# RWKV-6 time mixing beside a quantised MLP on eight cores: MLP scales spread by TensorE, loads by first use, three steps of each stage in another order

## The chip, the cores and the metric

The kernel runs on all 8 cores of one Trainium2 chip. Each core takes 2 of the 16 sequences and runs the same program; the cores do not talk to each other. The metric is device time in microseconds of the slowest core. Engines are named as in the profile: PE is TensorE (PEld its weight loads), DVE VectorE, ACT ScalarE, POOL GpSimd, SP the engine whose queue issues most transfers.

## What is computed

Input x is (16, 512, 256) in float32. It is layer-normed, and two branches of the normed input are added to it: time mixing with a decaying state per head (16 heads of 16), and an MLP with quantised weights and its own layer norm.

```python
xn = layernorm(x)
# time mixing: xs is xn shifted by one token
xx  = shift(xn) - xn
m   = tanh((xn + xx * maa_x) @ maa_w1)               # 5 parts of 32
xf  = xn + xx * (maa_f + m[f] @ maa_w2[f])           # f in w, k, v, r, g
r, k, v, g = xr @ W_r, xk @ W_k, xv @ W_v, silu(xg @ W_g)
w   = exp(-exp(decay + tanh(xw @ decay_w1) @ decay_w2))
y_t = r_t @ (S + u * k_t v_t);  S = S * w_t + k_t v_t
att = (groupnorm_per_head(y) * ln_gamma + ln_beta) * g @ W_o
# MLP, 256 -> 1024 -> 256, groups of 128 rows
w1  = (fc1_q - 128) * fc1_scales    # int32, one scale per group and column
w2  = (fc2_q - 128) * fc2_scales
mlp = xn + 0.5 * (silu(h @ w1 + b1) @ w2 + b2)   # h = layernorm(xn) * gamma + beta
out = x + att + mlp
```

## The kernel before

A core's 1024 tokens are cut into 4 units of 256 tokens, 0 to 3; units 0 and 1 are one sequence, 2 and 3 the other. Channels lie on the 128 partitions in two halves. The program is written out by hand: each engine has one list of steps, run strictly in that order, and semaphores tie the lists together. So an instruction that waits holds all that stands behind it on its engine.

A unit goes through these steps. `normalise` and `xn` put the normed tokens on the partitions; `shift` and `mix_rank` (VectorE) build the shifted input, `rank` (TensorE) its low-rank product, `mixes` and `mix_g` the five mixes, of which ScalarE's `mix` adds the bias (line 843) and VectorE's `scale_mix` multiplies by xx (line 1167). For units 0 and 1 VectorE's `add_early` adds xn; for later units a transfer of POOL does. `project` makes v, k, r and g, `decay_rank` and `decay_out` the decay. VectorE's `levels` combines pairs, fours and eights of tokens, TensorE's `scores` and VectorE's `inside_first` and `inside_last` do what lies within a block of 8 tokens; `inside_first` makes products p1, p2 and p4 from the PSUM tiles sc0, sc1 and sc2. Across blocks, `rises` (TensorE) makes each block's addition to the state, ScalarE's `odd_rises` and VectorE's `even_rises` lay it out, ScalarE's `grows` spreads the decay, `scan` runs the state, `times_r` multiplies it by r in four groups of 128x2048 (line 1290) and TensorE's `sum_y` adds them up in PSUM, where `y_out` fetches them. Group norm: `squares`, `group_var`, `inverse`, `deviation` (the square root, on ScalarE, line 940), `group_rstd`, `group_norm`, `gate`. MLP: `second_norm`, `z` and `split_z` prepare the input in two parts, `mlp_in` makes fc0, fc2, fc4 and fc6 of a unit, each drained by ScalarE's `mlp_silu` (line 965); `output` multiplies by fc2 and W_o, and `add_out` adds the result.

The main loop has stages s = 1 and 2. In each, unit s is in its state and MLP steps, n = s + 1 in its mixes and projections, and q = s - 1 in its group norm and output. Unit 0 and the first half of unit 1 run ahead of the loop; unit 3's state steps stand behind it.

PSUM: all tiles but y's sums lie in a ring of 7 banks. The function `tiles()` lists them in the order in which TensorE fills them; a tile may be filled when the tile 7 places ahead of it has been drained, by ScalarE or, for the names in `BY_VECTOR`, by VectorE.

MLP weights: fc1's integers and its 2 x 1024 scales, spread over 128 partitions by the transfer (1 MB written), land in two buffers. ScalarE subtracts 128 (`centre`, line 954), VectorE multiplies by the scales (`scale_fc1`), ScalarE rounds to the fast matmul format (line 1005), and VectorE subtracts to get the low part (`split_fc1`, line 1130); `mlp_in` uses both parts. fc2 goes through `centre` and `scale_fc2` (line 1136); its scales are loaded into the buffer of fc1 once that is free (`fc_ready`).

Loads are issued by SP in a fixed order, ahead of everything else; fc2's integers follow when the first low-rank product is done.

ScalarE's functions live in table sets; a change of set shows in the trace as ACT_TABLE_LOAD.

## Time and profile before

| | |
|---|---|
| median of 3 runs | 216.03 us (215.63 to 216.22) |
| the profiled execution | 215.49 us |
| its span, slowest core | 213.7 us (all cores 207.8 to 213.7) |
| TensorE busy | 182.2 us, 85% |
| VectorE busy | 154.0 us, 72% |
| ScalarE busy | 124.6 us, 58% |
| GpSimd busy | 26.7 us, 12% |
| mean granted TensorE clock, slowest core | 0.936 |

The span runs from the first to the last instruction of the core; the executed time is 1.8 us longer. Busy TensorE is not TensorE at its peak: at the lower clock a 128x256 matmul of the MLP follows the one before after 0.21 us, at the higher after 0.12. So the table tells which engine has little slack, and not where the time goes; for that the timelines are read, place by place.

### The profile page before, as it was taken

The numbers are of one execution on the slowest core, as the hardware profiler recorded it, in microseconds if no ns is written. First come the engines' busy times: TensorE is split into PE (matmuls) and PEld (weight loads), VectorE is DVE, ScalarE is ACT, GpSimd is POOL, SyncE is SP. The second block draws the span as 40 slices with busy tenths as digits, with TensorE's granted clock in tenths as the row PEclk, the third lists the DMA queues.
The fourth block names the chain that finished last, engine by engine and source line by source line (L and its number), as shares of the span: only waits on it lengthen the run. The fifth ranks groups of instructions, "written<-read, shape, count | busy, mean of one in ns | idle before, by whom it ended". The sixth has DMA issues, their size and how long they took to land. (4 is left out here: it accounts for less than half of the span.)

```text
span 213.7 us, 4042 instructions; the slowest of 8 cores (207.8 to 213.7 us)
## 1 busy us (share of the span) xinstructions
PE 182.2 (85%) x1602; PEld 135.8 (64%) x1602; DVE 154.0 (72%) x261; ACT 124.6 (58%) x239; POOL 26.7 (12%) x65
## 2 busy tenths in 40 slices
PE   7665999929769794988699999939899999699993
PEld 6334667717537653768367777738468878676882
DVE  3395499599999959606999928619998369994512
ACT  2337497995946376878278145993294179940400
POOL 2588100000000000632000000622000000000000
PEclk9978799996979999559999999997999999999999
DMA  4999500013000000292100010393000010000101
GB/s 94 242 344 308 156 5 0 2 55 144 0 3 0 0 3 0 43 157 34 20 0 2 3 49 2 53 147 52 0 0 0 0 52 3 3 0 0 51 2 49
DMA packets 8979, 11.09 MB, mean 52 GB/s; under 512 B 928, under 2 KB 8448, under 8 KB 8704
## 3 DMA queue, kind: packets, MB, share of 16 engines
q1 hardware_dynamic: 6240, 8.21, 12.5%
q0 software_dynamic: 2720, 2.62, 8.6%
q8 instruction: 13, 0.21, 0.5%
q14 instruction: 6, 0.05, 0.1%
...
## 5 line engine op out<-in xcount | busy, mean ns | idle before, releaser
L1290 DVE TENSOR_TENSOR z_buf<-start,rk 128x2048 f32<-128x2048 f32 x16 | 36.2, 2285 | 0.1
L641 PE MATMUL ring<-fc_sb,y 128*128 128x256 f32 x128 | 29.2, 381 | 0.0
L1167 DVE TENSOR_TENSOR mixed<-mixed,xx 128x512 f32<-128x512 f32 x20 | 13.4, 689 | 20.1 <-ACT mixed L843 20.1
L461 PE MATMUL ring<-hT_hi,fc_hi 128*128 128x256 f32 x64 | 21.5, 336 | 6.9 <-ACT y L965 6.9
L641 PEld LDWEIGHTS ring<-fc_sb,y 128*128 128x128 f32 x128 | 24.0, 190 | 3.9 <-issue 0.8
L433 POOL DMA_DIRECT2D mixed<-xnT x10 | 12.4, 1829 | 111.2 <-DVE mixed L1167 111.2
L461 PEld LDWEIGHTS ring<-hT_hi,fc_hi 128*128 128x128 f32 x64 | 14.1, 220 | 11.1 <-ACT y L965 8.8
L461 PE MATMUL ring<-hT_hi,fc_lo 128*128 128x256 f32 x64 | 20.0, 312 | 0.0
L612 PE MATMUL y_ps<-z_buf,gather 128*32 128x256 f32 x256 | 16.7, 384 | 3.8 <-DVE z_buf L1290 3.8
L461 PE MATMUL ring<-hT_lo,fc_hi 128*128 128x256 f32 x64 | 19.9, 311 | 0.0
L965 ACT ACTIVATE y<-ring,vec 128x256 f32<-128x256 f32 x32 | 13.2, 477 | 8.9 <-PE ring L461 8.8
L843 ACT ACTIVATE mixed<-ring,vec 128x256 f32<-128x256 f32 x40 | 15.4, 496 | 4.1 <-PE ring L502 3.4
L461 PE MATMUL ring<-xxx,w_sb 128*128 128x256 f32 (+1 forms) x32 | 9.6, 437 | 5.6 <-DVE xxx L1160 5.6
L461 PEld LDWEIGHTS ring<-hT_lo,fc_hi 128*128 128x128 f32 x64 | 14.1, 221 | 0.0
L461 PEld LDWEIGHTS ring<-hT_hi,fc_lo 128*128 128x128 f32 x64 | 14.0, 219 | 0.0
L612 PEld LDWEIGHTS y_ps<-z_buf,gather 128*32 128x32 f32 x256 | 6.9, 109 | 11.1 <-DVE z_buf L1290 4.9
L461 PE MATMUL ring<-mixed,wv_sb 128*128 128x256 f32 x32 | 9.0, 432 | 2.4 <-DVE mixed L1172 2.4
L461 PEld LDWEIGHTS ring<-xxx,w_sb 128*128 128x128 f32 (+1 forms) x32 | 4.5, 157 | 9.1 <-issue 4.7
L584 PE MATMUL ring<-vx,kt_sb 32*32 32x128 f32 x512 | 9.3, 342 | 1.1 <-DVE p L1231 0.7
L899 ACT ACTIVATE vx<-ring,here 128x512 f32<-128x512 f32 x16 | 9.8, 717 | 0.6 <-PE ring L567 0.6
L1280 DVE TENSOR_TENSOR_SCAN start<-grow,start 128x1056 f32<-128x1056 f32 x4 | 9.4, 2357 | 0.4
L584 PEld LDWEIGHTS ring<-vx,kt_sb 32*32 32x32 f32 x512 | 7.3, 117 | 3.4 <-ACT hT_hi L828 1.2
...
## 6 DMA issues: line engine op xcount, KB each, us to landing
...
y<-fc_s SPq DMA_DIRECT2D x2, 1024.0 KB, 8.8
y<-fc_q SPq DMA_DIRECT2D x1, 1024.0 KB, 9.9
fc_sb<-fc_q SPq DMA_DIRECT2D x1, 1024.0 KB, 11.8
...
x_sb<-x SPq DMA_DIRECT2D x1, 512.0 KB, 7.5
...
```

What stands on the lines that cost most here:

```text
L433: nc.gpsimd.dma_start(mixed[f][:, :, :], xnT[:, :, tok(n, 1)], accum_op=ALU.add).then_inc(mix_added[f], 16)
L461: last = nc.tensor.matmul(ring[0:rows, AT[name, u] % RING, part], w, m, start=start, stop=stop)
L584: last = nc.tensor.matmul(to, kt_sb[tokens, t, keys], vx[tokens, :, t, keys], start=True, stop=True)
L612: last = nc.tensor.matmul(y_ps[rows, g // 2], gather[:, k], z[:, i * 2 + lo, a], start=(k == 0), stop=(k == STRIPES - 1))
L641: nc.tensor.matmul(out, y1[q % 2][:, f, t * P:(t + 1) * P], fc2_sb[:, f], start=(f == 0), stop=False)
L843: last = activation(mixed[f][:, a], pair(TILE_OF[f], n)[:, a], ACT.Identity, bias=vec[:, k:k + 1])
L899: last = activation(vx[:, i].rearrange("p t c -> p (t c)"), bank("vt", u), ACT.Copy, scale=here[:, i:i + 1])
L965: last = activation(y1[u % 2][:, f + k], pair(f"fc{f}", u)[:, k], ACT.Silu, bias=vec[:, FC1B + f + k:FC1B + f + k + 1])
L1167: tt(m, m, xx[:, :, :], ALU.mult).then_inc(mix_scaled, 1)
L1280: nc.vector.tensor_tensor_scan(s, grow[:, :, :].rearrange("p l i -> p (l i)"), s, 0.0, ALU.mult, ALU.add).then_inc(scan_done, 1)
L1290: tt(z_of(u, g)[:, :, :, :], start[:, g * lanes:(g + 1) * lanes, 0:BLOCKS].unsqueeze(3).to_broadcast([P, lanes, BLOCKS, STEP]), rk[u % 2][ ...
```

## The change

1. **fc1's scales.** One transfer brings the 2048 scales as one row to one partition. `spread_scales` (TensorE, behind `mixes(0)`) multiplies a column of ones with it, four matmuls of 512 columns, so that four new ring tiles scale0 to scale3 hold the scales on all partitions. `scale_fc1` becomes four fused operations on VectorE, one per tile: integer minus 128, times scale. ScalarE's two `centre` go.
2. **Loads.** The order is by first use: the second part of x ahead of W_v, fc1's integers ahead of W_r and W_g, the third part of x last. fc2's scales have a buffer of their own and are loaded behind W_o.
3. **Ahead of the loop**, VectorE and ScalarE: `shift(0)` and `mix_rank(0)` ahead of `moments(1)`; `scale_fc1` between mixes R and G of unit 0; the rounding right behind mix G, `split_fc1` ahead of `levels(0)`; `split_z`, `shift(2)` and `mix_rank(2)` ahead of `inside_last(0)`; `levels(1)` and `split_z(1)` ahead of the last two `times_r(0)`; `y_out(0)` and `squares(0)` into stage 1; `scale_fc2` into stage 1, behind the gate. TensorE runs `mlp_in(0, 2)` ahead of `sum_y(0, 0)`, and the last two `sum_y(0)` behind `scores(1)` and the transposes of unit 1.
4. **In each stage:** TensorE runs `group_var(q)` behind `mix_g(n)` (it was ahead of `mixes(n)`) and `group_rstd(q)` behind `project(n, K_)` (ahead of `project(n, V_)`). ScalarE runs `mlp_silu(s, 0)` and mix G ahead of `odd_rises` and `grows`, and `deviation(q)` behind `values(n)`. VectorE runs `inverse(q)` between the mixes R and G, and `group_norm(q)` behind all four `times_r`. For the last unit `deviation` stands behind all four `mlp_silu`.

The core of the diff:

```diff
+SCALES = [f"scale{k}" for k in range(CT * F // BANK)]
 # tiles(), the order in the ring
-    order += ... of(0, *MIXES[:-1], "v", "td", "mg", "k", "dw", "r")
+    order += ... of(0, *MIXES[:-1], *SCALES, "v", "td", "mg", "k", "dw", "r")
 # for each s
-        order += of(s, "kt", "vt") + of(q, "var") + of(n, *MIXES[:-1]) + of(s, FCS[0]) + of(n, "mg") + of(s, *RISES)
+        order += of(s, "kt", "vt") + of(n, *MIXES[:-1]) + of(s, FCS[0]) + of(n, "mg") + of(q, "var") + of(s, *RISES)
-        order += of(s, FCS[3]) + of(q, "rstd") + of(n, "v", "td", "k", "dw", "r", "g") + of(q, *OUTS) + of(n, "z")
+        order += of(s, FCS[3]) + of(n, "v", "td", "k") + of(q, "rstd") + of(n, "dw", "r", "g") + of(q, *OUTS) + of(n, "z")
 # TensorE
+            def spread_scales():
+                pe.wait_ge(scales_loaded, 16)
+                pe.wait_ge(consts_ready, 1)
+                for k, name in enumerate(SCALES):
+                    fill(name, 0, [(slice(0, BANK), ones_row[:], sc1_row[:, k * BANK:(k + 1) * BANK], True, True)])
 # ScalarE
             mix(0, G_)
-            centre(fc1_loaded, 32, fc1, fc1_centred)
+            drained(act, SCALES[-1], 0)
+            activation(fc1_hi[:, :, :].rearrange("p a n -> p (a n)"), fc1, ACT.Copy).then_inc(fc1_rounded, 1)
 # VectorE
             def scale_fc1():
-                dve.wait_ge(fc1_centred, 1)
-                tt(fc1, fc1, sc1, ALU.mult).then_inc(fc1_scaled, 1)
+                dve.wait_ge(fc1_loaded, 16)
+                for k, name in enumerate(SCALES):
+                    dve.wait_ge(tile_filled, after(name, 0))
+                    w = fc1[:, k * BANK:(k + 1) * BANK]
+                    nc.vector.scalar_tensor_tensor(w, w.bitcast(I32), -128.0, bank(name, 0), ALU.add, ALU.mult
+                                                   ).then_inc(dve_drained, 1)
             def scale_fc2():
-                tt(fc2, fc2, sc2, ALU.mult).then_inc(fc2_ready, 1)
+                nc.vector.scalar_tensor_tensor(fc2, fc2.bitcast(I32), -128.0, sc2[:], ALU.add, ALU.mult).then_inc(fc2_ready, 1)
 # SP
-                sp.dma_start(wp_sb[0][:], rows(w_proj[0])).then_inc(proj_loaded[0], 16)
+                sp.dma_start(sc1_row, fc1_s.rearrange("a n -> (a n)").unsqueeze(0)).then_inc(scales_loaded, 16)
                 load_x(1)
-                load_x(2)
+                sp.dma_start(wp_sb[0][:], rows(w_proj[0])).then_inc(proj_loaded[0], 16)
...
+                load_x(2)
```

VectorE while it prepares units 0 and 1, before: mixed3 and mixed4 are the mixes R and G, y1_1 holds fc1's weights, y1_0 the spread scales.

```order
L1167 TENSOR_TENSOR mixed3<-mixed3,xx 128x512
L1172 TENSOR_TENSOR mixed3<-mixed3,xnT 128x512
L1167 TENSOR_TENSOR mixed4<-mixed4,xx 128x512
L1172 TENSOR_TENSOR mixed4<-mixed4,xnT 128x512
L1113 TENSOR_TENSOR xx<-xnT 128x512
L1160 SCALAR_TENSOR_TENSOR xxx<-xx,vec,xnT 128x256 x2
L1124 TENSOR_TENSOR y1_1<-y1_1,y1_0 128x2048
L1260 MEMSET start 128x32
```

After; `ring` is the PSUM ring with the scale tiles:

```order
L1171 TENSOR_TENSOR mixed3<-mixed3,xx 128x512
L1176 TENSOR_TENSOR mixed3<-mixed3,xnT 128x512
L1128 SCALAR_TENSOR_TENSOR y1_1<-y1_1,ring 128x512 x4
L1171 TENSOR_TENSOR mixed4<-mixed4,xx 128x512
L1176 TENSOR_TENSOR mixed4<-mixed4,xnT 128x512
L1114 TENSOR_TENSOR xx<-xnT 128x512
L1164 SCALAR_TENSOR_TENSOR xxx<-xx,vec,xnT 128x256 x2
L1135 TENSOR_TENSOR fc1_lo<-y1_1,fc1_hi 128x2048
L1264 MEMSET start 128x32
```

The scale operations now stand between mixes R and G, and the split into the low part (fc1_lo), which stood behind the mixes of unit 1, has the place of the old multiplication.

VectorE at the end of unit 0, before: z_buf is the output of `times_r`, fc2_sb the weights of fc2, y_sb0 that of unit 0, hT_lo that of `split_z`.

```order
L1290 TENSOR_TENSOR z_buf0<-start,rk0 128x2048
L1136 TENSOR_TENSOR fc2_sb<-fc2_sb,y1_1 128x2048
L1262 COPY start<-start 128x32
L1299 TENSOR_TENSOR y_sb0<-y_sb0,y_ps 128x512
L1120 TENSOR_TENSOR hT_lo<-hT,hT_hi 128x512
L1224 TENSOR_TENSOR y_sb1<-ring,v_sb1 128x512
L1225 TENSOR_TENSOR p1<-ring,v_sb1 128x256
L1228 TENSOR_TENSOR p2<-ring,v_sb1 128x512
L1231 TENSOR_TENSOR p4<-ring,v_sb1 128x1024
```

After:

```order
L1121 TENSOR_TENSOR hT_lo<-hT,hT_hi 128x512
L1294 TENSOR_TENSOR z_buf2<-start,rk0 128x2048
L1294 TENSOR_TENSOR z_buf0<-start,rk0 128x2048
L1266 COPY start<-start 128x32
L1228 TENSOR_TENSOR y_sb1<-ring,v_sb1 128x512
L1229 TENSOR_TENSOR p1<-ring,v_sb1 128x256
L1232 TENSOR_TENSOR p2<-ring,v_sb1 128x512
L1235 TENSOR_TENSOR p4<-ring,v_sb1 128x1024
L1240 TENSOR_TENSOR y_sb1<-y_sb1,p1 128x256
L1303 TENSOR_TENSOR y_sb0<-y_sb0,y_ps 128x512
```

The scaling of fc2 is gone from here, and y_sb0 is fetched behind the products p1, p2 and p4 of unit 1.

ScalarE in stage 1, before: vx are the values by token, rstd_wide the square root, start that of `odd_rises`, y_1 that of `mlp_silu`, y_sq that of `squares`, v_sb that of `values`.

```order
L899 ACTIVATE vx<-ring,here 128x512 x4
L843 ACTIVATE mixed<-ring,vec 128x256 x8
L940 ACT_TABLE_LOAD
L940 ACTIVATE rstd_wide<-var_inv 128x256
L915 ACTIVATE start<-ring,parity 128x32x2x4 x4
L907 ACTIVATE grow<-d 128x32x32
L965 ACT_TABLE_LOAD
L965 ACTIVATE y_1<-ring,vec 128x256 x2
L843 ACTIVATE mixed<-ring,vec 128x256 x2
L965 ACTIVATE y_1<-ring,vec 128x256 x4
```

After:

```order
L938 ACTIVATE y_sq<-y_sb 128x512
L852 ACTIVATE mixed<-ring,vec 128x256 x8
L967 ACTIVATE y_1<-ring,vec 128x256 x2
L852 ACTIVATE mixed<-ring,vec 128x256 x2
L924 ACTIVATE start<-ring,parity 128x32x2x4 x4
L916 ACTIVATE grow<-d 128x32x32
L967 ACTIVATE y_1<-ring,vec 128x256 x4
L827 ACTIVATE xnT<-ring 128x2x256
L967 ACTIVATE y_1<-ring,vec 128x256 x2
L875 ACTIVATE v_sb<-ring 128x512
L949 ACT_TABLE_LOAD
L949 ACTIVATE rstd_wide<-var_inv 128x256
```

The first silu stands ahead of `odd_rises`, the root comes behind all silu of the stage.

## Rows read from the trace of the kernel before

**Rows 1.** Table of waits, whole program: engine, tile, line, releaser: total us, times, longest

```profile
PE ring L461 <- ACT y L965: 6.9, 3, 3.4
...
PE ring L461 <- DVE xxx L1160: 5.6, 2, 3.1
```

**Rows 2.** Timeline of VectorE: start us, us, line, operation, count [idle before <- releaser]

```profile
18.52 0.72 DVE L1167 TENSOR_TENSOR mixed<-mixed,xx 128x512 f32<-128x512 f32 x1 [2.32 <-ACT mixed L843]
...
26.62 0.69 DVE L1167 TENSOR_TENSOR mixed<-mixed,xx 128x512 f32<-128x512 f32 x1 [2.68 <-ACT mixed L843]
...
42.53 2.29 DVE L1130 TENSOR_TENSOR fc_lo<-y,fc_hi 128x2048 fp32r<-128x2048 f32 x1 [2.36 <-ACT fc_hi L1005]
...
72.75 2.28 DVE L1290 TENSOR_TENSOR z_buf<-start,rk 128x2048 f32<-128x2048 f32 x1
74.96 2.29 DVE L1136 TENSOR_TENSOR fc_sb<-fc_sb,y 128x2048 f32<-128x2048 f32 x1
...
77.25 0.68 DVE L1299 TENSOR_TENSOR y_sb<-y_sb,y_ps 128x512 f32<-128x512 f32 x1
...
82.59 1.22 DVE L1231 TENSOR_TENSOR p<-ring,v_sb 128x1024 f32<-128x1024 f32 x1
```

**Rows 3.** Timeline of TensorE, same columns

```profile
20.02 3.27 PE L461 MATMUL ring<-mixed,wv_sb 128*128 128x256 f32 x8 [2.40 <-DVE mixed L1172]
...
83.95 1.15 PE L502 MATMUL ring<-m_sb,w_sb 32*128 32x256 f32 x16 [2.83 <-DVE p L1231]
...
97.05 0.39 PE L461 MATMUL ring<-hT_hi,fc_hi 128*128 128x256 f32 x1 [1.80 <-ACT y L965]
...
100.78 1.89 PE L461 MATMUL ring<-mixed,wv_sb 128*128 128x256 f32 x8
...
105.34 1.07 PE L612 MATMUL y_ps<-z_buf,gather 128*32 128x256 f32 x16 [1.67 <-DVE z_buf L1290]
...
131.66 1.15 PE L502 MATMUL ring<-m_sb,w_sb 32*128 32x256 f32 x16
...
135.72 1.89 PE L584 MATMUL ring<-vx,kt_sb 32*32 32x128 f32 x128 [0.23 <-ACT mixed L843]
...
142.69 0.39 PE L461 MATMUL ring<-hT_hi,fc_hi 128*128 128x256 f32 x1 [3.45 <-ACT y L965]
...
150.99 1.07 PE L612 MATMUL y_ps<-z_buf,gather 128*32 128x256 f32 x16 [0.72 <-DVE z_buf L1290]
...
174.57 0.96 PE L625 MATMUL ring<-head_mean,y_sq 128*128 128x16 f32 x8
...
185.36 0.38 PE L634 MATMUL ring<-ident,rstd_wide 128*128 128x128 f32 x2
```

**Rows 4.** Windows: busy us, count by engine; granted clock; DMA share; GB/s

```profile
85.40:96.60 11.20, 9.85 (x156) 7.87 (x154) 3.60 (x8) 8.70 (x18) 5.12 (x4) 0.54 0.66 95
...
143.40:146.80 3.40, 3.40 (x19) 3.40 (x18) 3.31 (x10) 1.53 (x4) 1.20 (x1) 0.51 0.28 41
```

**Rows 5.** Timeline of ScalarE, columns as in rows 2

```profile
88.13 1.28 ACT L940 ACT_TABLE_LOAD   x1
89.42 0.42 ACT L940 ACTIVATE rstd_wide<-var_inv 128x256 f32<-128x256 f32 x1
...
133.26 3.04 ACT L843 ACTIVATE mixed<-ring,vec 128x256 f32<-128x256 f32 x8
...
182.94 1.57 ACT L965 ACTIVATE y<-ring,vec 128x256 f32<-128x256 f32 x4
184.38 1.71 ACT L948 ACTIVATE mixed<-g_sb,vec 128x256 f32<-128x256 f32 x4
```

**Rows 6.** DMA issues: transfer, queue, count, KB each, median us from issue to landing

```profile
y<-fc_q SPq DMA_DIRECT2D x1, 1024.0 KB, 9.9
...
x_sb<-x SPq DMA_DIRECT2D x1, 512.0 KB, 7.5
```

**Rows 7.** Timeline of SP's queue: start us and us of the issue

```profile
8.89 0.62 SPq L362 DMA_DIRECT2D y<-fc_s  x1
```

More of the change, by code:

```diff
@@ L81, in tiles @@
     s, q = last, last - 1
-    order += of(s, "kt", "vt") + of(q, "var") + of(s, FCS[0], *RISES, *FCS[1:]) + of(q, "rstd")
+    order += of(s, "kt", "vt", FCS[0]) + of(q, "var") + of(s, *RISES, *FCS[1:]) + of(q, "rstd")
     return order + of(q, *OUTS) + of(s, "var", "rstd")
@@ L193, in time_mix_and_mlp @@
         idle = fc2_sb[:, 0]
-        sc1 = y1[0][:, :, :].rearrange("p f t -> p (f t)")
+        sc1_row = y1[0][0:1, :, :].rearrange("p f t -> p (f t)")
         fc1 = y1[1][:, :, :].rearrange("p f t -> p (f t)")
-        sc2 = fc1
         gate_gain, gate_bias = mixed[V_], mixed[W_]
@@ L730, in _ @@
                 values_by_token(s)
-                group_var(q)
+                if s == 1:
+                    sum_y(q, GROUPS - 1)
                 mixes(n)
@@ L734, in _ @@
                 mix_g(n)
+                group_var(q)
                 rises(s)
@@ L949, in gate_affine @@
                 last.then_inc(gates_ready, 1)
-            def centre(loaded, count, weights, centred):
-                act.wait_ge(loaded, count)
-                activation(weights, weights.bitcast(I32), ACT.Copy, bias=-128.0).then_inc(centred, 1)
             def mlp_silu(u, f):
@@ L1003, in _ @@
             xn(2)
-            act.wait_ge(fc1_scaled, 1)
-            activation(fc1_hi[:, :, :].rearrange("p a n -> p (a n)"), fc1, ACT.Copy).then_inc(fc1_rounded, 1)
             keys_by_token(0)
@@ L1367, in _ @@
             nc.vector.tensor_scalar(head_mean[:], head_mean[:], 1.0 / K, None, ALU.mult).then_inc(head_mean_ready, 1)
-            moments(1)
             shift(0)
             mix_rank(0)
+            moments(1)
             centre_wv()
             moments(2)
-            for f in MIX_ORDER:
+            for f in MIX_ORDER[:-1]:
                 scale_mix(0, f)
                 add_early(0, f)
+            scale_fc1()
+            scale_mix(0, G_)
+            add_early(0, G_)
             shift(1)
             mix_rank(1)
-            scale_fc1()
+            split_fc1()
             carry_over(0)
@@ L1389, in _ @@
                 add_early(1, f)
+            split_z(0)
+            shift(2)
+            mix_rank(2)
             inside_last(0)
@@ L1392, in _ @@
             scan(0)
-            split_z(0)
-            shift(2)
-            mix_rank(2)
             times_r(0, 0)
             times_r(0, 1)
+            levels(1)
+            split_z(1)
             times_r(0, 2)
-            levels(1)
             times_r(0, GROUPS - 1)
-            scale_fc2()
             carry_over(1)
-            y_out(0)
-            split_z(1)
             for s in range(1, UNITS - 1):
@@ L1407, in _ @@
                 inside_first(s)
+                if s == 1:
+                    y_out(q)
+                inside_last(s)
+                for f in MIX_ORDER[:-1]:
+                    scale_mix(n, f)
                 inverse(q)
-                inside_last(s)
-                for f in MIX_ORDER:
-                    scale_mix(n, f)
+                scale_mix(n, G_)
                 even_rises(s)
                 scan(s)
-                times_r(s, 0)
-                times_r(s, 1)
+                for g in range(GROUPS):
+                    times_r(s, g)
                 group_norm(q)
-                times_r(s, 2)
                 gate(q)
-                times_r(s, 3)
                 carry_over(s + 1)
+                if s == 1:
+                    scale_fc2()
                 if n + 1 < UNITS:
```

59 lines of the change are left out of this document (27 added, 32 removed).

## The prediction

> **What bounds the kernel now.** I read the table of waits first, then the timelines of VectorE, TensorE and ScalarE in order of time, then the windows that give TensorE's granted clock. The waits [rows 1] show TensorE held by two engines: 6.9 us in three places by ScalarE's silu of the MLP (line 965), 5.6 us in the first third by VectorE's shifted input. The timelines say where. Until about 84 us TensorE follows VectorE, which is itself held twice: 2.68 us for mix G of unit 0 and 2.36 us for the rounded MLP weights, which it then splits in 2.29 us [rows 2]. At 83.95 us TensorE starts the mixes of unit 2 after 2.83 us of waiting for a PSUM bank that VectorE's p4 product holds [rows 3]. From there TensorE has little slack but three kinds of holes: 1.80 us at 97.05 and 3.45 us at 142.69 for the silu, 1.67 us at 105.34 and 0.72 us at 150.99 for VectorE's state products [rows 3], and stretches at a lower clock: from 85.4 to 96.6 us 0.54 of full speed was granted, so nearly all of it at 1.2 GHz, and 0.51 from 143.4 to 146.8 us; each began a little after one of the longer waits [rows 4]. I measure the change at three marks on TensorE: mixes(2) at 83.95, mixes(3) at 131.66, and the end of values_by_token(3), which is the start of group_var at 174.57 [rows 3]; the span ends at 213.7, and 1.8 us lie around it in the profiled execution's 215.49 us.
>
> **To the first mark: VectorE's path through units 0 and 1.** Scaling by one fused operation from PSUM removes ScalarE's centring, so scale_fc1 can run where VectorE waited 2.68 us for mix G. Its four operations of 512 columns, at the 0.69 us of that width [rows 2], take 2.8 us. Eight operations from 18.52 us end at 23.9, so G's pair starts at 26.7 instead of 26.62: 0.1 us late. ScalarE rounds meanwhile. Behind shift and mix_rank the slot that held the old 2.29 us multiplication now holds split_fc1, also 2.29. So both the wait of 2.36 and the split of 2.29 at 42.53 go: gain 4.65. scale_fc2, 2.29 us at 74.96, moves past the mark: gain 2.29. y_out(0), 0.68 at 77.25, now stands behind inside_first(1): gain 0.68. split_z(1) still waits for ScalarE's z(1), in another place: taken as unchanged. Lastly the last mix tile of unit 2 takes the bank of sc1, not of sc2, since var moved behind it in the ring, so TensorE need not wait for p4: its 1.22 us minus a hand-over, 1.1 us [rows 2].
>
> Against this stands the third part of x, now loaded last. It landed 7.5 us after its issue, the MLP weights 9.9 us after theirs [rows 6]. Its place in SP's queue, the fifteenth, was left at 8.89 us [rows 7], so it lands between 16.4 and 18.8. Its moments take 1.8 us, and the first scaling stood at 18.52 [rows 2]: 0 to 2.1 us late, I take 0.6. The other loads moved on SP's queue are hidden: W_v goes out two places later, behind an 8 KB row and the x part that used to follow it, fc1's integers two earlier; W_r and W_g one later, and they are used some 10 us after the last x part lands. fc2's scales no longer wait for fc_ready and are in long before use. That shift(0) and mix_rank(0) go ahead of moments(1) I cost at nothing: TensorE's rank(0) gains what ScalarE's second normalise loses, and the mixes wait for the later of the two.
>
> The four scale matmuls have 512 columns each. Four of 256 columns take 1.89 us at full clock [rows 3], so four of 512 some 3.8; at 1.2 GHz 7.6. They fill the 2.40 us that TensorE waited before 20.02, and what follows took 3.27 us there, mostly at 1.2 GHz. At full clock they end at 21.4 and the V projection still ends near 23.3: nothing. At 1.2 GHz it is up to 3.8 us late; I take the first, because TensorE now stays busy there, and keep the second as a rival.
>
> Sum to mixes(2): 4.65 + 2.29 + 0.68 + 1.1 - 0.7 = **8.0 us** (5.9 to 8.7), so it starts near 76.0.
>
> **Mixes(2) to mixes(3), now 47.7 us.** silu(1,0) moves ahead of odd_rises and of the square root, so fc4 finds its bank free: 1.80 goes. The state products follow the scan without the group norm's 0.87 between them, and they start earlier against TensorE: 1.67 goes. Three things come. group_var now lies inside this stretch: 0.9, its row at 174.57 less the overlap with the next. rises takes the banks of the four mixes, the last of them mix R's; before, it was K's, and TensorE waited 0.23 for it at 135.72 [rows 3]. A mix takes ScalarE 0.76, an eighth of 3.04 twice [rows 5], so the wait becomes about 0.9, here 1.1 with squares(0) ahead. And output(0) waits for scale_fc2, which is queued behind four state products and the gate: about 1.0. Net 0.5 us of gain with the low clock as it was. That stretch cost half of 9.4 us of work, 4.7. Does it return? The new order makes TensorE wait before sum_y(0,2): it has only z_turn(1) and the scores to do while VectorE runs levels(1), waits for z(1) and then takes 2.28 for the next state product [rows 2]. I work that wait out at 3 to 5 us, no shorter than the 2.83 that stood before the old low stretch. So it returns, earlier, where part of it falls into waits for VectorE. I take half: **3.0 us** gained (0.5 to 5.3).
>
> **Mixes(3) to the values of unit 3, now 42.9 us.** 3.45, 0.72 and 0.23 go, and the 1.7 us that the 3.4 us at 0.51 cost, as no wait over 1 us is left ahead of it; 0.9 for group_var and 0.9 before rises come. **4.3 us** (2.6 to 4.3).
>
> **The last 39.1 us.** Here the square root of unit 2 moves behind all four silu. Before, ScalarE began silu at 182.94 behind a table load of 1.28 [rows 5]. Now from 181.6, with the first pair done, it has one pair (0.8), gate_affine (1.7), two pairs (1.6), the load (1.3) and the root (0.4): done at 187.4 where TensorE took the result at 185.36 [rows 3]. Late by 2.1. TensorE stands still for about 3.9 us, and so I expect a low stretch like the one after 3.45 us: 0 to 1.7, I take 0.8. Loss **2.9 us** (2.1 to 3.7). ScalarE loses one table load per stage as Sqrt, Tanh and Exp then need two; it is off the path there.
>
> A load's price in the trace is 1.28 us, with the next activation 0.01 us behind it [rows 5]. The Trainium skill, "ScalarE: Activation LUTs", section "What ACT_TABLE_LOAD costs", adds a drain of 1.38 us to every switch, 2.66 in all; by that the last stretch would be 1.4 us longer and the time 204.5. The trace does not agree.
>
> **Sum.** 8.0 + 3.0 + 4.3 - 2.9 = 12.4 us off 215.5: **203.1 us**. The profiled execution lies 0.5 us under the median shown, 216.03, so the same gain from the median would give 203.6; inside the range.
>
> **Rivals.**
> - *The silu's wait turns into one before rises.* TensorE now needs all four mixes before rises. If vx or squares delay them, the 1.80 and 3.45 come back there. For it: 0.9 is already priced. Against: ScalarE's work there is the same. Price 1.8 + 1.7 + a low stretch of 1.7, some 5: 208.
> - *The scales run at 1.2 GHz* and hold the ring: 3 us, 206. For it: the clock fell at 20.7 us before. Against: the wait that preceded it is filled.
> - *The first third is not bound by VectorE.* Then 8.0 is lost but for the 1.1: 210. Against: TensorE's 5.6 and 2.83 there end on VectorE.
> - *Both new waits leave the clock up:* 2.3 + 0.8 better, 200.
> - *Slower: a lasting low clock.* The two new waits are longer than any before, and if 1.2 GHz stays after them, each us of work takes two. It decides from 25 us at 1.2 GHz on top of mine, 12.4 lost; the longest stretch seen is 11.2 us [rows 4]. Over the whole of one stage, 39 us, it costs 19: 222.
>
> **Chances.** Forecast 0.50, rises 0.15, scales at 1.2 GHz 0.08, first third 0.09, clock up 0.12, lasting low clock 0.06. The range of 199 to 208.5 takes in the forecast, rises, scales and clock up, 0.85, less a little at its edges. A measurement of this kernel tells about 0.3% from no change. Faster 0.92, within 0.3% 0.02 (the low clock just at its point), slower 0.06.
>
> **What would show it.** Right: no gap on VectorE between unit 0's mixes and the scale operations; inside_first(1) near 74 us; mixes(2) near 76, mixes(3) near 121 and the end of values(3) near 160; TensorE's waits on line 965's silu gone; about 4 us of waiting ahead of the last transposes of the root, and 3 to 5 ahead of sum_y(0,2). Wrong: the first scaling far behind 19 us, fresh waits of over 2 us before rises, or a granted clock near 0.5 for over 11 us.

## The result, and the profile after

The changed kernel takes **206.3 us** (median of 4 runs, 205.7 to 208.4), the kernel before 215.9 beside it: a ratio of 0.957, 95% interval 0.950 to 0.965. The forecast was 203.1, range 199 to 208.5. The profiled execution took 205.77 us with a span of 204.0, where the forecast had a span of 201.3. In some runs the cores of one die are disturbed and slower: the ratios leave such runs out, the times in the table below are medians of all runs, and where the profiled execution was such a run (e6, e11) the rows shown are from the other die.

The table of waits of the changed kernel, TensorE's part (columns as in [rows 1]):

```profile
PE y_ps L619 <- DVE z_buf L1294: 5.0, 1, 5.0
PE ring L641 <- ACT rstd_wide L949: 3.5, 1, 3.5
...
PE ring L461 <- DVE mixed L1176: 2.4, 1, 2.4
```

The 6.9 us for the silu and the 5.6 for the shifted input of [rows 1] are gone. Two single waits have come, one for a state product and one for the square root. TensorE's timeline shows where they stand (columns as in [rows 3], whose marks it answers):

```profile
15.37 4.24 PE L461 MATMUL ring<-y,ones_row 1*128 1x512 f32 x8
22.05 3.44 PE L461 MATMUL ring<-mixed,wv_sb 128*128 128x256 f32 x8 [2.45 <-DVE mixed L1176]
...
73.45 1.93 PE L619 MATMUL y_ps<-z_buf,gather 128*32 128x256 f32 x16 [4.95 <-DVE z_buf L1294]
...
79.81 1.15 PE L502 MATMUL ring<-m_sb,w_sb 32*128 32x256 f32 x16
...
120.47 1.15 PE L502 MATMUL ring<-m_sb,w_sb 32*128 32x256 f32 x16
...
126.07 2.12 PE L591 MATMUL ring<-vx,kt_sb 32*32 32x128 f32 x128 [0.77 <-ACT mixed L852]
...
172.96 0.69 PE L641 MATMUL ring<-ident,rstd_wide 128*128 128x128 f32 x2 [3.52 <-ACT rstd_wide L949]
173.45 6.17 PE L648 MATMUL ring<-fc_sb,y 128*128 128x256 f32 x16
```

Mixes(2) starts at 79.81 instead of 83.95, mixes(3) at 120.47 instead of 131.66. VectorE's timeline gives the two delays ahead of the first mark:

```profile
18.85 1.41 DVE L1085 BATCH_NORM_STATS2 x_stats<-x_sb 128x6 f32<-128x256 f32 x4 [5.40 <-DMA x_sb<-x]
...
20.58 0.66 DVE L1171 TENSOR_TENSOR mixed<-mixed,xx 128x512 f32<-128x512 f32 x1
...
25.90 2.47 DVE L1128 SCALAR_TENSOR_TENSOR y<-y,ring 128x512 f32<-128x512 int32 x4
28.46 0.69 DVE L1171 TENSOR_TENSOR mixed<-mixed,xx 128x512 f32<-128x512 f32 x1
...
70.51 0.69 DVE L1121 TENSOR_TENSOR hT_lo<-hT,hT_hi 128x512 fp32r<-128x512 f32 x1 [2.55 <-ACT hT_hi L837]
71.12 4.49 DVE L1294 TENSOR_TENSOR z_buf<-start,rk 128x2048 f32<-128x2048 f32 x2
```

It waits 5.40 us for the x part that is now loaded last, and the first scaling stands at 20.58, 2.06 later than in [rows 2]. From there the scale operations run into the slot of mix G's wait without a gap, as forecast. At 70.51 split_z(1) waits 2.55 us for ScalarE, with the two state products behind it that TensorE needs. Windows of the changed kernel (columns as in [rows 4]) give the granted clock behind the waits:

```profile
72.60:79.20 6.60, 5.75 (x40) 3.72 (x44) 6.18 (x8) 1.62 (x3) 0.00 (x0) 0.51 0.01 2
80.00:126.00 46.00, 44.89 (x434) 33.88 (x432) 40.45 (x64) 31.16 (x66) 7.60 (x7) 1.00 0.22 36
126.50:130.80 4.30, 4.30 (x119) 3.90 (x107) 3.45 (x12) 3.44 (x8) 4.30 (x4) 0.61 1.10 156
173.40:178.00 4.60, 4.60 (x13) 3.71 (x12) 4.56 (x6) 1.48 (x4) 0.00 (x0) 0.50 0.02 4
```

The long stretch at half clock of [rows 4] is gone, but 1.2 GHz stands behind both new waits, and for a shorter while at 126.5. That the clock stays up from 80 to 126 us holds for this core; on the others the mean from 80 to 92 us is 0.86 or less, and they take some 1.0 us longer from mixes(2) to mixes(3) (41.7 by the median, for 40.7).

**By all eight cores.** The prediction was worked out on the slowest core of one execution. Cores differ, by when their loads land above all, so the runs are compared here by medians over the 8 cores, each core's marks read in its own timeline ("values(3)" is here the start of values_by_token(3)). The ratio is to the kernel before on the same chip, where that took 215.9 to 218.9 us.

| us | time | ratio (95%) | mixes(1) | mixes(2) | mixes(2) to (3) | mixes(3) to values(3) | values(3) to end |
|---|---|---|---|---|---|---|---|
| before | 215.9 | | 33.6 | 83.2 | 46.4 | 42.0 | 39.9 |
| changed | 206.3 | 0.957 (0.950-0.965) | 37.3 | 79.8 | 41.7 | 37.8 | 43.4 |
| e1 x early | 203.7 | 0.949 (0.942-0.957) | 33.3 | 75.9 | 41.8 | 38.4 | 43.5 |
| e2 root first | 203.5 | 0.951 (0.943-0.959) | 37.2 | 79.8 | 41.7 | 37.8 | 39.9 |
| e3 split later | 204.5 | 0.952 (0.944-0.960) | 37.9 | 76.5 | 42.3 | 38.4 | 43.3 |
| e4 stages only | 210.6 | 0.983 (0.975-0.992) | 32.3 | 80.9 | 41.4 | 40.1 | 43.4 |
| e5 fillers | 212.8 | 0.980 (0.977-0.983) | 37.6 | 81.3 | 41.0 | 42.7 | 44.4 |
| e6 before, fillers | 220.2 | none | 34.1 | 87.5 | 45.9 | 42.0 | 39.9 |
| e7 scales by DMA | 210.5 | 0.969 (0.965-0.973) | 41.5 | 84.0 | 41.7 | 37.8 | 43.4 |
| e8 three moves | 200.8 | 0.911 (0.905-0.916) | 34.9 | 73.5 | 42.3 | 39.0 | 39.9 |
| e9 fillers, sized | 206.3 | 0.951 (0.948-0.955) | 37.5 | 78.8 | 42.9 | 39.0 | 41.8 |
| e10 moves, fillers | 195.9 | 0.903 (0.900-0.906) | 34.8 | 73.4 | 41.7 | 38.2 | 39.9 |
| e11 moves, DMA | 197.7 | 0.912 (0.909-0.916) | 31.3 | 72.1 | 42.3 | 39.5 | 39.9 |
| e12 DMA, fillers | 198.7 | 0.904 (0.890-0.917) | 31.3 | 72.1 | 41.7 | 38.0 | 39.9 |

### The profile page after: what moved, and what is told of

It reads as the page before. It is cut to its first block, busy times and chain, and to the rows that moved or that the text cites. A ratio compares the mean times of both kernels' runs of the same rounds, so it can differ in the third digit from the quotient of the medians.

```text
span 204.0 us, 4056 instructions; the slowest of 8 cores (201.6 to 204.0 us)
## 1 busy us (share of the span) xinstructions
PE 181.5 (89%) x1610; PEld 134.5 (66%) x1610; DVE 155.1 (76%) x264; ACT 115.4 (57%) x233; POOL 27.6 (14%) x66
## 4 chain that ended last, share of the span: by engine, by line
PE 39%; DVE 8%; ACT 7%; issue 2%; DVEq 0%
PE ring L648 15%; PE ring L461 8%; PE y_ps L619 4%; DVE z_buf L1294 4%; PE ring L654 4%; PE ring L550 2%; PE ring L591 2%; ACT vx L908 2%; ACT mixed L852 1%; DVE start L1284 1%; ACT y L967 1%; DVE fc_sb L1140 1%; PE ring L574 1%; PE ring L683 1%; ACT start L924 1%
## 5 line engine op out<-in xcount | busy, mean ns | idle before, releaser
L648 PE MATMUL ring<-fc_sb,y 128*128 128x256 f32 x128 | 31.9, 406 | 0.4 <-DVE fc_sb L1140 0.4
L648 PEld LDWEIGHTS ring<-fc_sb,y 128*128 128x128 f32 x128 | 25.8, 205 | 5.4 <-issue 1.6
L619 PE MATMUL y_ps<-z_buf,gather 128*32 128x256 f32 x256 | 18.3, 413 | 5.0 <-DVE z_buf L1294 5.0
L461 PE MATMUL ring<-hT_hi,fc_hi 128*128 128x256 f32 x64 | 19.6, 307 | 0.0
L461 PE MATMUL ring<-hT_hi,fc_lo 128*128 128x256 f32 x64 | 18.5, 289 | 0.0
L461 PEld LDWEIGHTS ring<-hT_lo,fc_hi 128*128 128x128 f32 x64 | 12.6, 198 | 0.0
L806 ACT ACTIVATE xn_tok<-x_sb,ln 128x256 f32<-128x256 f32 x8 | 4.4, 593 | 12.7 <-POOL ln L422 12.7
L461 PEld LDWEIGHTS ring<-mixed,wv_sb 128*128 128x128 f32 x32 | 6.8, 224 | 5.1 <-DVE mixed L1176 3.9
L1275 DVE SCALAR_TENSOR_TENSOR start<-ring,parity,start 128x128 f32<-128x128 f32 x32 | 8.6, 343 | 1.0 <-ACT start L924 0.9
L461 PE MATMUL ring<-mixed,wg_sb 128*128 128x256 f32 x32 | 7.9, 391 | 1.4 <-DVE start L1275 1.4
```

The costliest lines, as they stand in the source:

```text
L461: last = nc.tensor.matmul(ring[0:rows, AT[name, u] % RING, part], w, m, start=start, stop=stop)
L619: last = nc.tensor.matmul(y_ps[rows, g // 2], gather[:, k], z[:, i * 2 + lo, a], start=(k == 0), stop=(k == STRIPES - 1))
L648: nc.tensor.matmul(out, y1[q % 2][:, f, t * P:(t + 1) * P], fc2_sb[:, f], start=(f == 0), stop=False)
L1275: last = nc.vector.scalar_tensor_tensor(s, own[:, :, t], parity[:, 0:1], s, ALU.mult, ALU.add)
```

## The experiments

**e1: the x part early.** SP's queue, in the changed kernel:

```
 sp.dma_start(wp_sb[0][:], rows(w_proj[0]))...
+load_x(2)
 ...
-load_x(2)
```

> The changed kernel, with the third part of x put back into its old place in SP's queue, right behind W_v; all else as changed. The changed kernel took 206.3 us and its VectorE began the first scaling at 20.58 us, 2.06 later than before, behind the moments of this part. Theory (the late x part costs the first third what VectorE loses): the first scaling near 18.5 us, levels(0) near 31.6 instead of 33.56, mixes(2) near 78 instead of 79.81, time 204.3 to 205.0 us. Rival (the scale matmuls, W_v or the MLP weights that now land later hold unit 0, so that the 2 us only change their name): mixes(2) within 0.5 of 79.8, time 206.0 to 206.7 us.

VectorE's timeline:

```profile
17.33 0.69 DVE L1171 TENSOR_TENSOR mixed<-mixed,xx 128x512 f32<-128x512 f32 x1 [1.25 <-ACT mixed L852]
...
28.05 0.69 DVE L1171 TENSOR_TENSOR mixed<-mixed,xx 128x512 f32<-128x512 f32 x1 [2.92 <-ACT mixed L852]
```

The first scaling comes 4.0 us earlier by the medians (16.8 for 20.8), and mixes(2) 4.0: the theory with a larger step, since the medians had lost more than the 2.06 of the profiled core. 203.7 us is a little below its range. So the place of this part in the queue alone moved the first mark by 4.0 us, where the forecast had 0.6. The last row, of the slowest core, shows what is late next: VectorE waits 2.92 us for mix G again, as TensorE puts the scale matmuls ahead of V. So it is on one other core; on four the wait is 1.3 us, and on two there is none.

**e2: the root first in the last unit.**

```
-mlp_in(u, 0); group_var(u - 1)
+group_var(u - 1); mlp_in(u, 0)
-mlp_silu(u, 0); odd_rises(u); grows(u); ...; mlp_silu(u, 6); deviation(u - 1)
+deviation(u - 1); odd_rises(u); grows(u); mlp_silu(u, 0); ...; mlp_silu(u, 6)
 # and in the old order: var ahead of fc0 in the ring, VectorE's inverse(q) ahead of inside_last(u)
```

> The changed kernel, with the last unit alone in its old order: group_var(2) and the square root ahead of the MLP, var ahead of fc0 in the ring; all else as changed. The stretch from the first matmul behind values(3) to the end took 39.1 us before and 43.7 in the changed kernel, whose TensorE waited 3.5 us for the root and then ran at a granted clock near half. Theory (the root behind the silu and the low clock that follows it are the whole loss): the wait gone, full clock behind it, the stretch 39 to 40 us, time 201.7 to 202.7 us. Rival (the root ahead of the silu makes TensorE wait for the silu, as it did at 97.05 and 142.69 us in the stages of the kernel before): a wait of 1.5 to 3.5 us for the silu comes back, the stretch 42 to 43.7 us, time 204.6 to 206.5 us.

TensorE's timeline, core 2:

```profile
169.69 0.39 PE L461 MATMUL ring<-hT_hi,fc_hi 128*128 128x256 f32 x1 [1.62 <-ACT y L967]
171.23 0.38 PE L641 MATMUL ring<-ident,rstd_wide 128*128 128x128 f32 x2
171.44 3.62 PE L648 MATMUL ring<-fc_sb,y 128*128 128x256 f32 x16
```

The last stretch is back at 39.9 us on every core, and the row of output_mlp behind the root takes 3.62 us instead of 6.17. The rival's wait for the silu is there too, 1.62 us, and it is cheaper than 3.52 with 1.2 GHz behind it. The time, 203.5, lies above the theory's 202.7 at most; it is that of the slowest core, which in the profiled execution was 4 us behind the others' median ahead of this stretch.

**e3: split_z(1) later.**

```
-split_z(1)
 times_r(0, 2)
 times_r(0, GROUPS - 1)
+split_z(1)
```

> The changed kernel, with split_z(1) on VectorE behind the last two state products of unit 0 instead of ahead of them; all else as changed. There VectorE waited 2.55 us for ScalarE's z(1) at 70.51 and then worked 0.7 us, while TensorE waited 4.95 us at 73.45 for the third state product, and ran at about half clock to 79.2 us. Theory (this wait of VectorE's is what TensorE waits for, and the wait brings the low clock): TensorE's wait falls to about 1.7 us, the clock stays at full speed behind it, mixes(2) at 76 to 77.3 instead of 79.81, time 202.8 to 203.8 us. Rival 1 (the wait shrinks and the low clock comes all the same): mixes(2) near 78, time near 204.5 us. Rival 2 (what comes next, VectorE's products of unit 1 and the banks that they hold, sets mixes(2)): mixes(2) within 0.5 of 79.8, time 205.8 to 206.6 us.

TensorE's timeline:

```profile
74.51 1.07 PE L619 MATMUL y_ps<-z_buf,gather 128*32 128x256 f32 x16 [1.71 <-DVE z_buf L1294]
...
79.03 1.15 PE L502 MATMUL ring<-m_sb,w_sb 32*128 32x256 f32 x16 [0.97 <-DVE p L1232]
...
84.67 2.58 PE L591 MATMUL ring<-vx,kt_sb 32*32 32x128 f32 x128 [0.79 <-ACT mixed L852]
```

The wait is 1.71 us for 4.95, the state sum takes 1.07 for 1.93, and mixes(1) to mixes(2) takes 38.6 us on every core instead of 42.4: the theory in that stretch. Mixes(2) now waits 0.97 us for a product, and a low stretch appears behind rises of unit 1: of the 3.8 us 0.6 return in each of the next two stretches, and a late x part (0.6 by mixes(1)) hides some of the rest. 204.5 us, above the 203.8 of the theory.

**e4: the stage order alone**, put on the kernel before (in each stage and on each engine the order of the changed kernel; scales, loads and prologue as before):

```
 # ScalarE; the other engines and the ring likewise
 for f in MIX_ORDER[:-1]: mix(n, f)
-deviation(q); odd_rises(s); grows(s); mlp_silu(s, 0); mix(n, G_)
+mlp_silu(s, 0); mix(n, G_); odd_rises(s); grows(s)
 ...
 values(n)
+deviation(q)
```

> The kernel before, with the new order of the stages and of the last unit alone (silu, mix G, square root, group_var, the four state products together, on all engines and in the ring); scales, loads and VectorE's prologue as before. Theory (parts add, and the stages' gain of 5.5 us from mixes(2) to the end rests in part on the clock that the prologue leaves): a wait ahead of mixes(2) of 1.5 to 2.8 us and a low stretch behind it remain, the waits on line 965's silu are gone, the stretch from mixes(2) to mixes(3) takes 43 to 46 us and not 40.7, time 210.5 to 214 us. Rival 1 (the stage order alone brings the full clock and the whole 7.05 us of the first stage): that stretch near 41 us, time 209 to 210.5 us. Rival 2 (the stage order is worth nothing without the prologue): time 215.5 us or more.

From mixes(2) to mixes(3) it takes 41.4 us by the median, the full gain of the changed kernel: rival 1 by the stretch. In the next stretch, 40.1 us, it has 1.9 of the 4.2. The time, 210.6, is at the border; in the profiled execution one core took 45.7 in the first of these stretches. The two cores' windows, with the same stretch of the program in both:

```profile
core 0 of [0, 1, 2, 3, 4, 5, 6, 7], span 204.9 us
...
84.00:88.00 4.00, 4.00 (x144) 3.31 (x143) 3.68 (x8) 3.04 (x9) 2.81 (x4) 1.00 0.26 39
...
core 2 of [0, 1, 2, 3, 4, 5, 6, 7], span 209.6 us
...
84.00:88.00 4.00, 4.00 (x15) 2.94 (x14) 2.67 (x5) 2.84 (x9) 2.85 (x4) 0.50 0.26 38
```

and the mixes of unit 2 ahead of it on TensorE, core 0 and core 2:

```profile
80.88 1.15 PE L502 MATMUL ring<-m_sb,w_sb 32*128 32x256 f32 x16 [2.50 <-DVE p L1228]
...
80.84 2.09 PE L502 MATMUL ring<-m_sb,w_sb 32*128 32x256 f32 x16 [2.49 <-DVE p L1228]
```

One program, the same wait of 2.5 us at the same time, and one core goes on at 2.4 GHz, the other at 1.2 from its first matmul behind the wait. So a wait makes a low stretch possible, not certain. The Trainium skill, "TensorE: Matmul & The Clock Gate", Part 1, says that the gate's window runs on its own, not from the kernel's start, so that a kernel's number of slow matmuls varies from run to run; the two cores agree with that.

**e6: fillers ahead of mixes(2) in the kernel before**, matmuls that nobody reads, into a bank that is free:

```
+def fillers(name, u, count):
+    bank_free(pe, AT[name, u])
+    for _ in range(count):
+        nc.tensor.matmul(bank(name, u)[:, 0:C], ident[:], wp_sb[0][:, 0], start=True, stop=True)
 ...
 drained(pe, "w1", n)
+if n == 2: fillers("mv", n, 11)
```

> The kernel before, with 11 useless matmuls of the same kind, some 2.6 us at full clock, queued ahead of the mixes of unit 2, where TensorE waits 2.83 us for VectorE's p4 and then ran from 85.4 to 96.6 us at a granted clock of 0.54; nothing else changed. What is computed of the result is unchanged. It asks how much of the first stage's gain, 46.4 to 41.7 us from mixes(2) to mixes(3) by the medians of the 8 cores, is the clock alone. Theory (the clock alone is most of it): full clock from 84 us on, the stretch 42 to 43.5 us, time 212 to 213.5 us. Rival (with the clock up, TensorE only comes sooner to the silu at line 965, and what the clock gives returns there as a longer wait): the wait of 1.8 us at 97.05 grows to 3.5 to 5 us, the stretch 45 us or more, time 215 us or more.

They took 5.00 us and not 2.6: in these timelines a matmul of this type has two records, so that x22 are 11 matmuls, of 0.45 us each. So mixes(2) came late (87.5 for 83.2 by the medians), but the question is answered behind it. Core 3 with fillers, timeline and a window, then the same matmul of core 3 before:

```profile
79.33 5.00 PE L690 MATMUL ring<-wv_sb,ident 128*128 128x256 f32 x22
...
94.82 0.58 PE L461 MATMUL ring<-hT_hi,fc_hi 128*128 128x256 f32 x1 [3.28 <-ACT y L973]
...
96.00:100.00 4.00, 4.00 (x21) 4.00 (x20) 3.91 (x10) 1.67 (x4) 1.20 (x1) 0.50 0.45 65
```

```profile
95.24 0.58 PE L461 MATMUL ring<-hT_hi,fc_hi 128*128 128x256 f32 x1 [3.04 <-ACT y L965]
```

With the clock up from 84 us to the wait, TensorE waits 3.28 us for the silu, not the 1.80 of [rows 3], and behind this longer wait it runs at 1.2 GHz. By the medians the wait ends 10.6 us behind mixes(2) instead of 11.8, and of these 1.2 us 0.5 are left at mixes(3): the stretch takes 45.9 for 46.4, the rival, with a wait just short of its 3.5. Before, too, a core that ran faster to this place waited longer, 3.04 us on core 3. So in the old order the low clock and the silu's wait were for the most part one cost seen twice: a faster TensorE waited longer for ScalarE, and was slow behind that wait instead of ahead of it.

**e5 and e9: fillers in the changed kernel**, 18 and 13 of them, then 9 and 7:

```
 scores(1)
+fillers("kt", 1, 9)
 sum_y(0, 2)
 ...
+fillers("rstd", u - 1, 7)
 group_rstd(u - 1)
```

> The changed kernel, with useless matmuls (ident by a slice of W_v, 256 columns, into a free bank of the ring, overwritten later) queued on TensorE where it waits: 18 ahead of sum_y(0,2), some 4.3 us at full clock, and 13 ahead of the last unit's transposes of the root, some 3.1 us. What is computed of the result is unchanged. This prices the low clock by itself, since the waits stay as long as they are. By the medians of the 8 cores, the changed kernel takes 42.4 us from mixes(1) to mixes(2) and 43.4 us from values(3) to the end. Theory (the granted clock falls because TensorE stands still, and each low stretch costs what it adds to the matmuls behind the wait): full clock behind both, 40 to 41 us and 41 to 42 us in the two stretches, time 202 to 204 us. Rival (the clock falls all the same, or VectorE's products set mixes(2) anyway): within 0.5 us of 42.4 and 43.4, time 205.8 to 206.8 us.

> The run with useless matmuls in the changed kernel again, at their true length: 18 of them took 8.04 us there, 0.447 each, so that they outlasted the wait. Now 9, some 4.0 us, ahead of sum_y(0,2), where TensorE waits 4.95 us, and 7, some 3.1 us, ahead of the last unit's transposes of the root, where it waits 3.5. What is computed of the result is unchanged. Theory (the low clock behind these two waits is a cost of its own, on top of the wait): sum_y(0,2) to mixes(2) takes 3.5 us instead of 6.4, mixes(1) to mixes(2) 39.5 to 41 us instead of 42.4, the last stretch 41 to 42 us instead of 43.4, time 201 to 203.5 us. Rival 1 (VectorE's products hold mixes(2), so the clock gives nothing there): 42 us or more and 41 to 42 us, time 204 to 205.5 us. Rival 2 (matmuls more move TensorE's later stops without a named cause, 3.1 us in rises of unit 2 in the first run of this kind, to a worse place): 208 us or more.

e5 was mis-sized as e6 was. It also met something that none of the theories had. TensorE's timeline of e5:

```profile
71.32 8.04 PE L695 MATMUL ring<-wv_sb,ident 128*128 128x256 f32 x36
...
129.36 1.86 PE L591 MATMUL ring<-vx,kt_sb 32*32 32x128 f32 x124 [0.77 <-ACT mixed L860]
134.32 0.63 PE L591 MATMUL ring<-vx,kt_sb 32*32 32x128 f32 x4 [3.10 <-issue]
```

Four records, two matmuls, short of the end of rises, TensorE stands still for 3.10 us with nothing to wait for in the profile, and 1.2 GHz follows. On six cores it stops at this very place, for 2.4 to 3.2 us, and the stretch takes 42.6 us or more; on the other two it runs through, and the stretch takes 39.1. e9, at the true size:

```profile
76.34 1.07 PE L619 MATMUL y_ps<-z_buf,gather 128*32 128x256 f32 x16 [0.86 <-DVE z_buf L1302]
...
80.40 1.15 PE L502 MATMUL ring<-m_sb,w_sb 32*128 32x256 f32 x16 [0.50 <-DVE p L1240]
...
86.03 2.58 PE L591 MATMUL ring<-vx,kt_sb 32*32 32x128 f32 x128 [0.79 <-ACT mixed L860]
```

Behind both filled waits the clock stays at 2.4 GHz: 1.07 us for the state sum where it was 1.93, mixes(1) to mixes(2) 41.4 on every core (42.4; the theory said 41 at most), the last stretch 41.8 (43.4). That prices the low clock at 1.0 and 1.7 us there. Yet the time is what it was, 206.3. 1.2 us come back in each of the two stretches between, where rises waits 0.79 us and runs slowly behind that. No theory named this; the nearest is rival 2 without its 208.

**e7: the scales by DMA**, in the changed order of loads:

```
+sp.dma_start(sc1, spread(fc1_s...))   # behind fc1's integers
-spread_scales()
```

> The changed kernel, with the MLP scales spread over the partitions by a DMA again (1 MB written, in the queue behind the MLP integers, ahead of W_r, W_g and the last x part) and no scale matmuls; VectorE scales in one fused operation of 2048 columns from SBUF; all else as changed. Theory (spreading by TensorE is free there, and it takes 1 MB out of a queue in which the x part is last): the x part lands some 2.5 to 3.5 us later, the first scaling moves from 20.8 (median of the cores) to 23 to 24.5 us, mixes(2) 1.5 to 3.5 us later, time 207.8 to 210 us. Rival 1 (the 4.2 us of scale matmuls ahead of V are on the path of unit 0, and their loss makes up for the transfer): mixes(2) within 0.7 us, time 205.6 to 207 us. Rival 2 (the transfer is hidden): time 203.5 to 205.5 us.

VectorE's timeline:

```profile
24.84 1.41 DVE L1078 BATCH_NORM_STATS2 x_stats<-x_sb 128x6 f32<-128x256 f32 x4 [11.16 <-DMA x_sb<-x]
```

The first scaling, behind the x part, comes 4.6 us later (25.4 by the medians, for 20.8), mixes(2) 4.2, and the time is 4.1 us longer. The theory, a little beyond its range: here, what delayed the transfer that VectorE waits for was paid in full.

**e8: the three moves of e1 to e3 together.** Singly their times can't be told from the changed kernel's, since the ratios' intervals overlap; the marks of all eight cores can.

> The changed kernel with all three moves together: the third x part behind W_v, split_z(1) behind the state products of unit 0, and the last unit in its old order. Singly they gave, by the medians of the 8 cores, 4.0 us to mixes(2), 3.8 us from mixes(1) to mixes(2), and 3.6 us in the last stretch. Theory (three places that do not touch each other, so they add): mixes(1) near 33.3, mixes(2) near 72 to 73, the last stretch 39.9 us, time 195 to 198 us. Rival (two of them share a wait: with the x part early and VectorE free, TensorE waits for something else ahead of mixes(2)): mixes(2) 74 to 76 us, time 198 to 200.5 us.

The runs lie from 197.1 to 212.4 us. Their median, 200.8, is just above the rival's range; the two that the ratio uses, 197.1 and 198.4, are at the upper end of the theory's. By the marks it lies between the two, with mixes(2) at 73.5. The stretch from mixes(1) to mixes(2) has all of e3's gain and the last all of e2's; mixes(1), at 34.9, has 2.4 of the 4.0. TensorE, then VectorE:

```profile
16.34 4.02 PE L461 MATMUL ring<-y,ones_row 1*128 1x512 f32 x8
20.29 3.78 PE L461 MATMUL ring<-mixed,wv_sb 128*128 128x256 f32 x8
```

```profile
28.06 0.69 DVE L1171 TENSOR_TENSOR mixed<-mixed,xx 128x512 f32<-128x512 f32 x1 [2.88 <-ACT mixed L852]
```

With the x part early the scale matmuls are no longer free: V starts behind them, at 1.2 GHz, and VectorE waits 2.88 us for mix G. Up to mixes(1), e8 and e1 are the same program, so what is missing there is not the price of putting the moves together: the wait for mix G is 2.9 us on five of the eight cores here and on two in e1.

**e10: the three moves with fillers** behind rank(0) and ahead of rises of units 1 and 2:

```
 rank(0)
+fillers("xn", 1, 2)
 ...
+fillers("rise0", s, 2)
 rises(s)
```

> The three moves together, which gave 200.8 us, with useless matmuls (ident by a slice of x) in two kinds of place: 2, some 0.9 us, between rank(0) and the transposes of unit 1's xn, where TensorE waits 0.77 us, and 2 ahead of rises of units 1 and 2, where it waits 0.8. What is computed of the result is unchanged. With the three moves, the clock fell at 19 us and stood at 0.50 from 20 to 26 us, V took 3.78 us instead of 1.9, and VectorE waited 2.88 us for mix G; behind rises another low stretch of some 4 us came in units 1 and 2. Theory (short waits of TensorE bring the low clock there as well): full clock from 16 to 30 us, V in 1.9 us, mixes(1) 2 to 3 us earlier than 34.9 (median of the cores), mixes(2) to mixes(3) 41 us instead of 42.25 and mixes(3) to values(3) 38 instead of 39.0, time 195.5 to 198.5 us. Rival (the clock falls all the same, since it follows something other than these gaps): stretches within 0.5 us of the three moves, time 200 to 202 us.

195.9 us (195.0 to 196.2), inside the theory's range, by one of its two parts. TensorE, and the windows:

```profile
79.23 1.11 PE L695 MATMUL ring<-x_sb,ident 128*128 128x256 f32 x4
80.27 1.90 PE L591 MATMUL ring<-vx,kt_sb 32*32 32x128 f32 x128
```

```profile
20.00:26.00 6.00, 6.00 (x13) 3.28 (x12) 5.33 (x9) 1.39 (x3) 3.19 (x6) 0.50 0.81 264
26.00:194.00 168.00, 158.38 (x1549) 119.65 (x1548) 138.11 (x213) 108.02 (x214) 12.49 (x10) 1.00 0.13 24
```

Ahead of rises the fillers take the place of the wait, and from 26 us to the end the clock is at full speed. The two stages take 41.6 to 41.7 and 38.1 to 38.3 us on every core, where e8 had 41.5 to 43.6 and 37.8 to 40.2. Behind rank(0) they did nothing: the clock is at 0.50 from 20 to 26 us, as in e8.

**e11 and e12: the three moves with the scales by DMA, last in the queue**, VectorE scaling in one operation behind mix_rank(1); e12 also has e10's fillers ahead of rises.

> The three moves together, with the MLP scales spread by a DMA of 1 MB at the very end of the prologue's queue, behind W_g, and without the scale matmuls; VectorE scales in one operation behind shift and mix_rank of unit 1, ScalarE rounds behind the receptances, VectorE splits ahead of inside_first(0). It asks what spreading by TensorE costs once the x part is no longer last: with the three moves TensorE had no wait from 15.4 to 53 us, 4.0 us of that in scale matmuls. Theory (then TensorE is the bound of unit 0, and the scale matmuls are on its path): V starts some 2 to 4 us earlier, VectorE's wait of 2.88 us for mix G falls below 1, mixes(1) 2 to 4 us earlier than 34.9 (median of the cores), mixes(2) 1 to 3 us earlier than 73.5, time 197.5 to 200 us. Rival (the 1 MB slows what lands at the end of the prologue, W_r and W_g or the scales themselves, and VectorE or TensorE waits for that instead): mixes(2) at 73 to 76 us, time 200.5 to 204 us.

> The three moves with the MLP scales by DMA at the end of the queue, which took 197.7 us, and with the 2 useless matmuls ahead of rises of units 1 and 2 that kept the clock at full speed there in the run before (not those behind rank(0), which changed nothing: V still took 3.78 us). What is computed of the result is unchanged. It asks whether the two add, and is the candidate for the fastest version. Theory (they add, since they lie in different stages): mixes(2) at 72 to 72.5 (median of the cores), mixes(2) to mixes(3) 41.6 us instead of 42.3, mixes(3) to values(3) 38.2 instead of 39.5, time 194 to 195.7 us. Rival (a low stretch kept off at rises appears at a later wait, as it did when the waits ahead of sum_y(0,2) and the root were filled): the two stretches together 81 us or more, time 196 to 198 us.

e11, core 2, TensorE and then VectorE:

```profile
17.92 1.99 PE L462 MATMUL ring<-mixed,wv_sb 128*128 128x256 f32 x8 [2.36 <-DVE mixed L1165]
```

```profile
22.88 0.69 DVE L1160 TENSOR_TENSOR mixed<-mixed,xx 128x512 f32<-128x512 f32 x1 [1.03 <-ACT mixed L845]
```

On the cores shown, V starts 2.4 us earlier than in e8 and runs at full clock, mix G's wait falls from 2.88 to 1.03, mixes(1) comes 3.6 and mixes(2) 1.4 us earlier by the medians: the theory in each mark but the wait, expected below 1. The 2.2 us between the two marks are about VectorE's split of the weights, 2.28 us, which now stands behind mixes(1). The ratio, 0.912, can't be told from e8's 0.911, whose runs spread widely. In e12 the parts add by the marks (72.1, 41.7, 38.0, a median span of 191.6 us, the shortest of all), but its runs lie from 195.0 to 210.7 with a median of 198.7, over the theory's 195.7; the three that the ratio uses are 195.0, 195.3 and 197.7. By the ratios e10 and e12 can't be told apart; e10 is the steadier, 9.7% under the kernel before and some 5.7% under the changed one by the two ratios.

## Why the prediction was right or wrong

The sign and the range were right; the forecast was 3.2 us too low. Of its four terms the first failed, and the second and fourth were mis-sized by the clock. On the profiled cores the first fell 3.9 us short and the second gave 4.0 more than forecast: that the total was no more than 2.7 us off there is partly luck.

- **To mixes(2): 8.0 forecast (5.9 to 8.7), 4.1 by the profiled cores, 3.4 by the medians.** This step failed, in two terms. "It lands between 16.4 and 18.8 ... 0 to 2.1 us late, I take 0.6": it landed at the far end. On the profiled core it was issued at 7.82 us, ahead of the 8.89 assumed, and took 11.0 us to land, where the bounds had 7.5 and 9.9. The first scaling came 2.06 late there and 2.9 by the medians; e1 prices the place in the queue at 4.0 us of mixes(2). No row spoke for 0.6 rather than 2.1. (The lower bound of 5.9 takes 2.1 off a sum that has lost 0.6 already; it should be 6.5, and the measured gain is below both.) And the wait ahead of sum_y(0,2) was foreseen at 3 to 5 us (it was 4.95), but charged to the clock of the next stretch alone. It stands ahead of the mark: e3 prices it at 3.8. "split_z(1) still waits for ScalarE's z(1), in another place: taken as unchanged" is where that was lost: in the new place two state products queue behind it. Without both (e8) mixes(2) is 9.7 us earlier than before, where the step without its lateness says 8.6, so its other terms together came to no less than forecast; no run measures them one by one.
- **The scale matmuls at nothing:** right here, 4.24 us where 3.8 was said, in time that TensorE had. But only because the x part was late: e8 and e11 show them on the path once it is early.
- **Mixes(2) to mixes(3): 3.0 (0.5 to 5.3), 7.05 by the profiled cores, 4.7 by the medians.** The waits for the silu went as forecast. Mis-sized was the low clock, 4.7 us of which half was to return: no long stretch of it came back here, and by the median of e4 the new order gives the gain by itself. e6 shows what was wrong in the form of the sum: 1.80 for the silu and 4.7 for the clock were added up as two costs, and with the clock up ahead of that wait 0.5 us were gained by the medians. A further part is the core: the slowest core of before took 47.7 us, the median 46.4.
- **Mixes(3) to values(3): 4.3 (2.6 to 4.3), 3.1 by the profiled cores, 4.2 by the medians.** Right on six cores of eight. On the profiled one a low stretch behind rises, which was forecast as gone, cost 1.2 us.
- **The end: 2.9 lost (2.1 to 3.7), 4.6 by the profiled cores, 3.6 by the medians.** The mechanism and the wait were right: the root 1.9 us later against 2.1 forecast, 3.52 us of waiting against 3.9. Mis-sized was the clock behind it: output_mlp took 6.17 us against 3.62 at full speed, 2.5 for a forecast of 0.8 and a bound of 1.7, on this core. e9 prices it at 1.7 by the medians.
- **The table load at 1.28 us** held: in ScalarE's timeline of the changed kernel below, the load starts 0.02 us behind the silu's end and the root stands 0.01 behind the load. The time of 204.5 us, by the drain of the Trainium skill ("ScalarE: Activation LUTs", section "What ACT_TABLE_LOAD costs"), has no support in these rows.

```profile
169.59 1.59 ACT L967 ACTIVATE y<-ring,vec 128x256 f32<-128x256 f32 x4
171.20 1.28 ACT L949 ACT_TABLE_LOAD   x1
172.49 0.42 ACT L949 ACTIVATE rstd_wide<-var_inv 128x256 f32<-128x256 f32 x1
```

Of the rivals none came. The wait before rises was 0.77 us and no more, and no low clock lasted.
